# A kernel of attention, two expert layers and three layer norms: an order of its own for the last attention tile, and routing flags that are scattered apart from the rows

## The diff under test

- The loop over attention tiles ends one tile earlier, and the last tile (15) is written out for each engine: queries, keys, gate and scores first, then its values, then the output projection of tile 14, then its own. The splitting of the first three context weights (`low_ctx`) stands between these steps and behind them.
- In a slot tile, GpSimd computes the normalizer (`rstd2`) ahead of the scatters. The routing flags of a tile (chosen or not, 48 numbers per token) are scattered by themselves into `flag_rows`; rows and seed follow, in two functions. The router's logits alternate between two PSUM banks.
- The flags are read with 16 tokens per partition. A running sum along each partition and one small multiplication with a triangular matrix give the places, first for 8 experts, later for the other 40; the first group's table is built in two halves of 4 experts. Instead of a round trip through memory, a multiplication with `spread` puts the tokens of the places onto 96 partitions (`place_token`).
- ScalarE and VectorE wait for all seeds (`y_seeded`) ahead of the first copy of gathered rows; the last two seeds are issued behind the first three gathers.
- In the last stretch three pieces of the first sum load before the second sum is complete, the rest of the two sums in turn; the last two of nine pieces are single tiles of 128 tokens.

The core of the diff:

```diff
 ROW = D + E2
-LAST = 8
-LT = NT // LAST
+PIECES = [(j, j + 2) for j in range(0, NT - 2, 2)] + [(NT - 2, NT - 1), (NT - 1, NT)]
+LAST = len(PIECES)
+EARLY = 3
 SPARE = 2 * P
...
+            sp.wait_ge(flags_kept[1], 16 * (SLOT_T // 2))
+            sp.dma_start(whole(flag_rows), flags_d[0:TOK, :].rearrange("(p j) n -> p j n", j=NT)).then_inc(flags_in, 16)
+            experts(sp, load_expert)
+
+
+            sp.wait_ge(place_made, NG + 2)
+            def rows_of(rows_d, q):
+                lo, hi = PIECES[q]
+                return rows_d[lo * P:hi * P, :].rearrange("(j p) n -> p j n", p=P)
+
+            def load_rows(p, q):
                 rows_d, rows, arrived = ((y_d, y_all, y_in), (y2_d, y2_all, y2_in))[p]
-                for q in range(LAST):
-                    at_least(sp, arrived[q % 2], 16 * (q // 2))
-                    sp.dma_start(rows[:, LT * q:LT * (q + 1), :], rows_d[LT * q * P:LT * (q + 1) * P, :].rearrange("(j p) n -> p j n", p=P))\
-                      .then_inc(arrived[q % 2], 16)
+                at_least(sp, arrived[q % 2], 16 * (q // 2))
+                sp.dma_start(rows[:, slice(*PIECES[q]), :], rows_of(rows_d, q)).then_inc(arrived[q % 2], 16)
+
+            sp.wait_ge(y_added[0], 32 * (E2 // 2))
+            for q in range(EARLY):
+                load_rows(0, q)
+            sp.wait_ge(y_added[1], 32 * (E2 // 2))
             for q in range(LAST):
-                js = slice(LT * q, LT * (q + 1))
+                load_rows(1, q)
+                if q + EARLY < LAST:
+                    load_rows(0, q + EARLY)
+            for q in range(LAST):
                 sp.wait_ge(out_made, q + 1)
-                sp.dma_start(d["out"][LT * q * P:LT * (q + 1) * P, :].rearrange("(j p) n -> p j n", p=P), y_all[:, js, :])\
-                  .then_inc(out_kept, 16)
+                sp.dma_start(rows_of(d["out"], q), y_all[:, slice(*PIECES[q]), :]).then_inc(out_kept, 16)
             sp.wait_ge(out_kept, 16 * LAST)
...
-            tiles_of_a(pe, a_tile)
-            sum_squares(NB - 1, CH - 1)
-            turn_r(NB - 1, CH - 1, o_normed, NT - 1)
-            project_o(NB - 1, CH - 1, NT - 1, 3 * NB)
-
-
-            BT, BS, BH, BY, BX, BL = 0, 1, 3, 4, 6, 7
+            tiles_of_a(pe, a_tile, CH - 1)
+            b, c, t = NB - 1, CH - 1, NT - 1
+            turn_q(t)
+            sum_squares(b, c - 1)
+            gate_low(b, c)
+            turn_k(t)
+            gate_high(t)
+            score(t)
+            turn_r(b, c - 1, k_silu, NT)
+            pe.wait_ge(o_gated, t)
+            pe.wait_ge(st_new, 3 * b + c)
+            for g in range(G):
+                pe.matmul(ps[:, PO, g * P:(g + 1) * P], state[:, (c - 1) % 2, g, :], q_decT[:, g, :], start=(g == 0), stop=False, skip_group_check=True)
+            own_values(c, t)
+            sum_squares(b, c)
+            project_o(b, c - 1, t, 3 * NB)
+            turn_r(b, c, o_normed, t)
+            project_o(b, c, t, 3 * NB)
+
+
+            BT, BS, BH, BY, BX, BL = 0, 1, 3, 4, 6, (7, 5)
...
+            def ahead_of(ns, bank, made):
+
+                pe.wait_ge(tab_v, 2 * made)
+                pe.matmul(ps[:, bank, ns], before_b[:, :], sel_so_far[:, ns, NT - 1], start=True, stop=True).then_inc(pos_made, 1)
...
+            def spread_table(done, size=GE):
+
+                pe.wait_ge(tab_masked, done + 1)
+                at_least(pe, place_made, done)
+                pe.matmul(ps[0:HALF, 7, 0:size * NBB], spread[0:size * NA, :], tab[0:size * NA, 0:size, :].rearrange("r n b -> r (n b)"),
+                          start=True, stop=True).then_inc(tab_spread, 1)
...
+            first, second = slice(0, GE), slice(GE, E2)
+            pe.wait_ge(c_half, 2)
+            ahead_of(first, 0, 1)
+            table(0, 0, GE // 2)
+            spread_table(0, GE // 2)
+            table(1, GE // 2, GE // 2)
+            spread_table(1, GE // 2)
+            ahead_of(second, 1, 2)
+            pe.wait_ge(tstep, 7)
 
 
...
+            act.wait_ge(ctx_in, 16)
+            act.wait_ge(k_made, NT)
+            high_ctx(0)
+            spread_r(b, c - 1)
+            high_o(t - 1)
+            square(t)
+            high_ctx(1)
+            spread_r(b, c)
+            high_o(t)
+            high_ctx(2)
             act.wait_ge(wo_made, NT)
             high_ctx(E1 - 1)
...
+            act.wait_ge(y_seeded[0], 16 * (SLOT_T - SLOT_T // 2))
+            act.wait_ge(y_seeded[1], 16 * (SLOT_T // 2))
             copy_x(0, 0)
             experts(act, c_expert)
...
+            tiles_of_a(dve, a_tile, CH - 1)
+            b, c, t = NB - 1, CH - 1, NT - 1
+            decay_q(t)
+            finish_x1(b, c - 2)
+            plus_eps(b, c - 1)
+            low_g1(b, c)
+            mask(t)
+            norm_o(b, c - 1)
+            gate_o(t)
+            low_o(b, c - 1)
+            plus_eps(b, c)
+            low_ctx(0)
+            layer_norm1(b, c - 1)
+            norm_o(b, c)
+            low_o(b, c)
+            low_ctx(1)
+            finish_x1(b, c - 1)
+            layer_norm1(b, c)
+            finish_x1(b, c)
+            low_ctx(2)
             low_ctx(E1 - 1)
 
 
-            BT, BS, BH, BY, BL = 0, 1, 3, 4, 7
+            BT, BS, BH, BY, BL = 0, 1, 3, 4, (7, 5)
...
                 dve.wait_ge(router_v, v0 + 4)
-                dve.tensor_scalar(not_chosen[:, :], marked[:, :], TAKEN / 2, -1.0, ALU.is_le, ALU.add).then_inc(rstep, 1)
+                at_least(dve, flags_kept[p], 16 * (k - 1))
+                dve.tensor_scalar(flags[:, place, :], marked[:, :], TAKEN / 2, None, ALU.is_le).then_inc(flagged, 1)
...
+                else:
+                    route(*before_it(p, k))
...
+                dve.tensor_tensor_scan(sel_so_far[:, ns, :].rearrange("p n j -> p (n j)"), same_expert[:, ns, :].rearrange("p n j -> p (n j)"),
+                                       sel_t[:, ns, :].rearrange("p n j -> p (n j)"), 0.0, ALU.mult, ALU.add).then_inc(tab_v, 1)
+                dve.wait_ge(tab_v, done + 2)
+
+            def places(ns, bank, done):
+
+                size = ns.stop - ns.start
+                dve.wait_ge(pos_made, bank + 1)
+                dve.tensor_tensor(count[:, ns, :], sel_so_far[:, ns, :], ps[:, bank, ns].unsqueeze(2).to_broadcast([P, size, NT]), ALU.add).then_inc(tstep, 1)
+                dve.wait_ge(tstep, done + 1)
+                dve.scalar_tensor_tensor(place_i[:, ns, :], count[:, ns, :], float(NBB - 1), sel_t[:, ns, :], ALU.add, ALU.mult).then_inc(tstep, 1)
+                dve.wait_ge(tstep, done + 2)
+                dve.tensor_single_scalar(a_i[:, ns, :], place_i[:, ns, :], 4, ALU.arith_shift_right).then_inc(tstep, 1)
+                dve.tensor_single_scalar(b_i[:, ns, :], place_i[:, ns, :], NBB - 1, ALU.bitwise_and).then_inc(tstep, 1)
                 dve.wait_ge(tstep, done + 4)
-                dve.tensor_scalar(place_i[:, :, ns], place[:, :, ns], -1.0, None, ALU.add).then_inc(tstep, 1)
...
+            first, second = slice(0, GE), slice(GE, E2)
+            dve.wait_ge(flags_in, 16)
+            so_far(first, 0)
+            places(first, 0, 0)
+            one_hots_b(0, 0, GE // 2)
+            one_hots_a(0, 0, GE // 2)
+            hot_ids(0, 0, GE // 2)
+            one_hots_b(0, GE // 2, GE // 2)
+            mask_table(0, GE // 2)
+            one_hots_a(0, GE // 2, GE // 2)
+            cut_table(0, 0, GE // 2)
+            hot_ids(1, GE // 2, GE // 2)
+            so_far(second, 2)
+            mask_table(1, GE // 2)
+            cut_table(1, GE // 2, GE // 2)
+            places(second, 1, 6)
...
+            dve.wait_ge(y_seeded[1], 16 * (SLOT_T // 2))
             copy_x(0, 0)
             keep_w(0, 0, 0, 0)
+            dve.wait_ge(tab_made, 2)
+            one_hots_b(1)
+            one_hots_a(1)
...
+            def scatter_x2(j, p, k, place):
                 at_least(pool, x2_kept[p], 16 * k)
-                at_least(pool, y_seeded[p], 16 * k)
                 pool.wait_ge(routed, 2 * k + p + 1)
                 settle(pool)
                 pool.indirect_dma_start(out=x2_d, out_offset=bass.IndirectOffsetOnAxis(ap=slot_token[:, j:j + 1].bitcast(U32), axis=0),
                                         in_=x2o[:, place, :], in_offset=None).then_inc(x2_kept[p], 16)
+
+            def seed_y(j, p, k, place):
+                at_least(pool, y_seeded[p], 16 * k)
+                pool.wait_ge(x2_made, 2 * k + p + 1)
+                settle(pool)
                 pool.indirect_dma_start(out=y_d, out_offset=bass.IndirectOffsetOnAxis(ap=slot_token[:, j:j + 1].bitcast(U32), axis=0),
                                         in_=x2o[:, place, 0:D], in_offset=None).then_inc(y_seeded[p], 16)
+
+            def scatter_flags(j, p, k, place):
+                at_least(pool, flags_kept[p], 16 * k)
+                pool.wait_ge(flagged, 2 * k + p + 1)
+                settle(pool)
+                pool.indirect_dma_start(out=flags_d, out_offset=bass.IndirectOffsetOnAxis(ap=slot_token[:, j:j + 1].bitcast(U32), axis=0),
```

(164 more changed lines are left out.)

339 lines of the change are left out of this document (140 added, 199 removed).

## The computation

```python
x = _layernorm(x + _L0_attn_ref(x, Wq, Wk, Wv, Wo, Wg1, Wg2, norm_weight))   # chunked linear attention, 16 heads,
                                                                              # chunks of 128, gated, RMS norm per head, @ Wo
x = _layernorm(x + _L0_xattn_ref(x, token_ids, ctx, ctx, ctx))               # 4 experts of 512x512, picked by the token's id
x = _layernorm(x + _L0_ffn_ref(x, gate_weight, gate_up, down, old_to_new))   # 48 experts, top 8 per token, 192 places each
```

```python
oh = (flat_e[:, None] == jnp.arange(E)[None, :]).astype(jnp.int32)
pos = jnp.sum(jnp.cumsum(oh, axis=0) * oh, axis=-1) - 1
valid = pos < CAP
xb = jnp.zeros((E, CAP + 1, H), x.dtype).at[flat_e, pos_c].set(x[tok])
...
final = jnp.zeros_like(x).at[tok].add(y * w[:, None])
```

## Where the time went without the edit

| what | before |
|---|---|
| time, median of 3 runs | 1000.11 us |
| the profiled execution: time, span | 996.64 us, 994.8 us |
| attention's last part, 312 to 357 us: TensorE busy, granted clock | 19.23 of 45.00 us, 0.68 |
| slot tiles, 390 to 520 us: TensorE, VectorE, GpSimd busy | 118.14, 95.05, 54.15 of 130.00 us |
| routing table, 541 to 577 us: TensorE, VectorE busy | 5.61, 20.89 of 36.00 us |
| the 48 experts, 577 to 930 us: TensorE busy, DMA share | 342.87 of 353.00 us, 0.97 |
| last stretch, 942 to 995 us: VectorE busy, DMA share, GB/s | 20.04 of 53.00 us, 0.77, 245 |

### Profiler output for the unedited kernel

The page is one execution under the profiler, slowest core; times in us unless marked ns, Lnnn a source line. Parts: engine busy times, 40 slices in busy tenths (PEclk is TensorE's granted clock), DMA queues, the critical chain, the costliest instruction groups (busy, mean ns, idle before and its releaser), DMA issues.

```text
span 994.8 us, 17953 instructions
## 1 busy us (share of the span) xinstructions
PE 826.4 (83%) x5706; PEld 705.3 (71%) x5707; DVE 638.1 (64%) x1442; ACT 401.1 (40%) x805; POOL 453.5 (46%) x424
## 2 busy tenths in 40 slices
PE   6899999999997559988893189999999999999600
PEld 5778887877786348878882078888888888888500
DVE  6777567657765536777774747666676667675415
ACT  5332232333223213333221035665665665665404
POOL 0322432342343123444432047777677677776435
PEclk9999999999999679999996589999999999999855
DMA  9621211121111032222222169999999999999686
GB/s 321 241 97 44 68 61 42 42 84 42 42 62 34 11 122 70 84 99 97 89 77 78 23 178 258 276 277 259 268 278 254 281 273 259 274 273 269 112 268 240
DMA packets 79291, 154.92 MB, mean 156 GB/s; under 512 B 17136, under 2 KB 17264, under 8 KB 78864
## 3 DMA queue, kind: packets, MB, share of 16 engines
q1 hardware_dynamic: 57280, 99.42, 30.7%
q0 software_dynamic: 21968, 54.95, 22.8%
HBM read 110.25 MB, written 44.09 MB: 155 GB/s over the span
## 4 chain that ended last, share of the span: by engine, by line
PE 56%; DVE 17%; issue 10%; DMA 7%; POOL 6%; ACT 2%; DVEq 0%; POOLq 0%; SPq 0%; ACTq 0%
PE ps L879 17%; PE ps L583 14%; PE ps L892 10%; PE ps L868 3%; PE ps L689 2%; DVE arena L1268 2%; DMA w_lo<-y_rows 2%; POOL y_rows L1695 2%; DMA arena<-y_rows 2%; POOL arena L1671 1%; POOL x_rows L1693 1%; PE ps L611 1%; PE ps L620 1%; PE ps L724 1%; PE ps L629 1%
## 5 line engine op out<-in xcount | busy, mean ns | idle before, releaser
L879 PE MATMUL ps<-arena,raw 128*128 128x192 f32 x1152 | 198.8, 330 | 3.5 <-DVE arena L1548 3.1
L879 PEld LDWEIGHTS ps<-arena,raw 128*128 128x128 f32 x1152 | 189.8, 191 | 13.1 <-DVE arena L1548 8.6
L1737 POOL DMA_INDIRECT y_rows<-arena x96 | 153.4, 1598 | 92.6 <-issue 71.8
L1728 POOL DMA_INDIRECT w_lo<-x_rows,arena x96 | 103.5, 1078 | 55.1 <-issue 28.6
L583 PE MATMUL ps<-w_hi,x_hi 128*128 128x512 f32 (+1 forms) x332 | 78.2, 358 | 4.3 <-DVE x_lo L1310 3.5
L1577 DVE TENSOR_TENSOR w_hi<-raw,w_hi 128x512 fp32r<-128x512 f32 x48 | 33.2, 692 | 64.4 <-ACT w_hi L1081 53.9
L1064 ACT ACTIVATE arena<-ps,arena 96x512 f32<-96x512 f32 x48 | 32.8, 683 | 103.0 <-PE ps L892 103.0
L583 PE MATMUL ps<-w_lo,x_hi 128*128 128x512 f32 (+1 forms) x332 | 74.2, 346 | 0.0
L583 PE MATMUL ps<-w_hi,x_lo 128*128 128x512 f32 (+1 forms) x332 | 74.1, 346 | 0.0
L892 PE MATMUL ps<-w_hi,x_hi 128*96 128x512 f32 x192 | 63.4, 412 | 12.6 <-issue 6.0
L1624 POOL TENSOR_TENSOR arena<-arena,attn_pack 128x512 f32<-128x512 f32 x12 | 16.8, 1403 | 114.1 <-DVE arena L1203 114.1
(11 more groups left out here) (219 smaller groups left out, 1793.2 us busy)
## 6 DMA issues: line engine op xcount, KB each, us to landing
raw<-in_gu SPq DMA_DIRECT2D x48, 768.0 KB
raw<-in_dn SPq DMA_DIRECT2D x48, 256.0 KB
raw<-in_dn SPq DMA_DIRECT2D x48, 128.0 KB
y_rows<-zero SPq DMA_DIRECT2D x20, 256.0 KB
arena<-in_xT SPq DMA_DIRECT2D x16, 256.0 KB
x_res<-in_x SPq DMA_DIRECT2D x16, 256.0 KB, 2.8
raw<-in_ctxw SPq DMA_DIRECT2D x1, 4096.0 KB, 14.3
x_rows<-x1o SPq DMA_DIRECT2D x16, 256.0 KB, 2.0
```

The costliest lines, as they stand in the source:

```text
L879: m = pe.matmul(out, wgu[p][:, q, part * P:(part + 1) * P], xgT[:, p, q, :], start=(q == 0), stop=(q == KC - 1))
L1728: pool.indirect_dma_start(out=xg[:, place, h, :], out_offset=None, in_=x2_d, in_offset=bass.IndirectOffsetOnAxis(ap=place_token[:, n, h:h ...
L1737: pool.indirect_dma_start(out=(y_d, y2_d)[p], out_offset=bass.IndirectOffsetOnAxis(ap=place_token[:, n, h:h + 1].bitcast(U32), axis=0), in ...
```

## On the chip

The edit saved 3.0% of the run time.

The kernel takes 969.01 us after the change (median; 967.56 to 972.36) against 999.97 us before: ratio 0.9697, 95% interval 0.9663 to 0.9731. By the medians that is 31.0 us less. The profiled execution took 969.0 us, its span is 967.2 us, 27.6 us less than the span before; what follows is read from one profiled execution of each kernel.

A forecast was written before the change was run, and what follows sets the result against it. TensorE was taken to bound the slot-tile and expert stages, with three chains of waits leaving it nearly idle. Gains of 9 + 13 + 10 + 13 less 2 made 43 us: 957 us predicted, range 942 to 974.

The forecast's parts named there:

- the four places: Where the change was to gain: attention's end 9, slot tiles 13, routing 10 net, the end 13 us.
- Routing, 15 us won, 5 given back: Routing table: earlier flags, 8 experts first, list kept in chip free about 15 us; late row scatters return 5; net 10.
- Attention's end, 9 us: End of attention: tile 15 scored and summed earlier, weight splits of 1.72 + 4.46 us deferred; 9 us off.
- Slot tiles, 13 us: Slot-tile stage: GpSimd's power ahead of the scatters removes TensorE's 10.5 us wait for the normed row; 13 us off.
- Last stretch, 13 us: Final sums: three pieces load during the last scatter, the rest interleaves, with the stores behind; 13 us off.
- Experts, 2 us more: Expert stage: a small table multiplication per group adds 2 us.
- The strongest way to be slower: GpSimd's queue holds tile buffers, 2 us on each of 17 tiles; late seeds and final loads cancel gains: about 1012 us.

## Review

### Why the prediction was near, and where its terms were mis-sized

The main cause of the measured gain, and its largest single part, is the shorter chain of the routing table. From the last normed row to the first expert multiplication it went from 45.9 to 34.2 us, 11.7 of the 27.6 us by which the profiled span shrank. It won 17.2 us and gave 5.6 back. With the flags scattered behind the rows again the stretch took 37.6 us, and with the first table built for 8 experts at once 38.1 us. The rest of what it won, counting 8 experts ahead of the other 40 and keeping the list in the chip, was read from the two traces (5.3 to 1.15 us for the counting, 4.6 to 1.9 us from the finished table to the places) and not tried alone. Attention's end gave 3.8 us of the 27.6, the slot tiles 6.0 and the last stretch 7.0.

The forecast was 957 us in a range of 942 to 974; 969 us was measured: a gain of 31 us by the medians where the terms add up to 43. The direction and the four places were right; three of the four gains were too large, by 18 us together in the traces.

- *Routing, 15 us won, 5 given back.* Measured 17.2 and 5.6. The largest saving ahead of the sorting is that only flags have to land: the last scatter was issued 5.5 us after the last normed row instead of 9.6 and landed in 2.2 us instead of 4.66. The part given back was named rightly: both copying engines waited for two row scatters that GpSimd issued behind six gathers. With those two issued earlier the stretch took 29.2 us and the kernel 963.5 us.
- *Attention's end, 9 us.* Measured 3.8 us, and 3.8 to 6.8 us over all runs of this order; with the old order put back alone the stretch took 45.7 us, as before, and the kernel 975.4 us. The gating of tile 15 did come forward, by 7.6 us. The splits alone did not hold it before: TensorE finished tile 15's values at 332.0 us, VectorE its splits at 332.1 us, and the new order moved both.

  Behind the gating 4.0 us were lost again, which the term put at nothing. Of these, 1.9 us came before tile 15's normalizing: there two paths ended within 0.3 us of each other, TensorE's projection of tile 14, 5.07 us at a granted clock of 0.61 (319 to 345 us), with tile 14's layer norm behind it, and GpSimd's power, which took 4.78 us instead of 2.92 because a split now ran beside it. Another 1.0 us was tile 15's projection, 5.5 us instead of 4.6. In three runs of the new order at a clock of 0.70 to 0.78 the chain went through the power, and the stretch took 38.9 to 40.5 us. With that split moved away alone, at a clock of 0.77, the power took 2.93 us and the stretch 37.6 us, 1.3 to 1.6 us less than at a like clock. The last 1.2 us were the first gather of the slot tiles: two more splits ran beside its issue, which took 2.26 us; before it took 1.07 us, with no split beside it, and 1.07 us again with the old order. That case was not tried alone.

  The Trainium skill states on its page "SBUF — State Buffer", in the section "SBUF: two separate sides", that a VectorE instruction with two inputs in SBUF and a GpSimd instruction that reads SBUF exclude each other for a whole instruction. The trace agrees for the power: the split ended at 330.13 us and the power 2.80 us later, about its length alone.
- *Slot tiles, 13 us.* Measured 6.0 us. The failing step is that TensorE's wait for the normed row would simply vanish. It did vanish (10.5 us before), but TensorE's next wait had been hidden behind it: the output multiplication needs the high part that ScalarE makes from the turned rows. TensorE now waits for that, up to 0.9 us a tile, and the interval from tile to tile went from 8.74 to 8.51 us. Of the 6.0 us, 4.2 came from this interval and 2.0 from the end of the last tile. With the scatters put back ahead of the power alone, the stretch took 170.6 us against 168.6, so the power's place in the tiles before the last is only about a third of the gain. In the last tile the power started 0.2 us behind its input instead of 1.6, another 1.4 us, read from the traces. What makes up the rest stays open. Candidates in the diff are the second bank for the router's logits and the routing of the last tile but one ahead of the last tile's normed row. GpSimd did not become the limit, as forecast: it was busy 73 of 137 us, 4.5 us a tile where 6.5 were forecast.
- *Last stretch, 13 us.* Measured 7.0 us. Two steps of it failed. It counted on three pieces loading during the last scatter as something new, but before, the first sum's loads already began at 942.43 us, ahead of the last expert's scaling (943.33 us) and of its scatter (944.90 us). The gain came from taking the two sums in turn: the first addition started 11.4 us after that scaling instead of 20.8. And once the loads come earlier, VectorE ends the stretch: it was busy 9.0 of 10 us between 940 and 950 us, 2.6 to 2.8 us a pair of tiles, as before the change, and from the first addition to the end it took 33.0 us instead of 30.7. With the old order of loads put back alone the stretch took 49.9 us.
- *Experts, 2 us more.* Measured 0.7 us more.

The strongest way to be slower, scatters that pile up in GpSimd's queue, did not occur.

### What to carry to other kernels

When a wait is taken away, look for the next wait behind it on the same engine: the gain is the difference of the two, not the first alone. Work that is moved off a chain has to run somewhere; check what runs beside it there, on GpSimd above all when the work is a two-input VectorE instruction. A late dependence that looks harmless (a scatter issued behind six gathers) can hold two engines that have everything else they need; the last line of the chain of waits ahead of a stage names it. Compare a stretch between two traces at a like granted clock; here one of some 40 us, with the same code in it, took 3.0 us less at 0.78 than at 0.61.

### What was not expected of the hardware

GpSimd's power over 128x16 elements took 4.78 us beside a two-input split of 128x2048 elements on VectorE in every run of the changed order, 2.92 us one tile earlier, and 2.93 us once the split was moved.

The same instructions at attention's end ran at different speeds from run to run. Between 319 and 345 us TensorE's mean granted clock was 0.61 in the profiled run of the change (0.63 before it), 0.71 with the old order of loads, 0.77 with the scatters ahead of the power and 0.78 with the flags behind the rows. Each is a mean between the engine's two levels, 1.2 GHz (0.50) and 2.4 GHz (1.00). Ahead of that window, from 280 to 312 us, TensorE was busy 30.74 of 32 us at 1.00 in the profiled run of the change; in the window TensorE was busy 17.76, 13.84, 14.51 and 12.77 of 26 us in the four runs. Tile 14's output projection in it took 5.2 us in the profiled run of the change and 3.0 us in a run at 0.77. None of the three edits touches that stretch, and the length of attention's end was 41.9, 40.5, 39.2 and 38.9 us in that order.
